# A transformer layer with routed experts on one Trainium2 core: w1 split on chip, its products as three fp32r products, one gate and one mixed tile moved

## The chip, the cores and the metric

One core of one Trainium2 chip. The metric is the device time of one execution in microseconds; the kernel before takes 229.08 us (median of three runs, 228.32 to 229.12).

## The reference, cut to what matters

```python
h = patches(x) @ W.T + b                                  # 32 images x 36 patches = 1152 tokens, 768 -> 256
h = layernorm(h + attention(h))                           # 16 heads, causal, sigmoid in place of softmax
xf = h.reshape(-1, 256)                                   # feed-forward: 8 experts, two a token, and a shared one
scores = softmax(xf @ gate_w.T)                           # [1152, 8]
_, idx = top_k(scores + gate_b, 2)
rw = zeros.at[token, idx].add(scores at idx)
he = silu((einsum('td,edh->teh', xf, w1) + b1) * (einsum('td,edh->teh', xf, w3) + b3))   # 8 x 256 x 352
y = einsum('te,ted->td', rw, einsum('teh,ehd->ted', he, w2) + b2)
z = expert(xf, sw1, sb1, sw3, sb3, sw2, sb2)
out = layernorm(h + y + z)
```

All inputs and the output are float32.

## The kernel before

The program is written engine by engine: each engine runs its own list in order, and waits on semaphores for the others. It has these stages.

Embedding (0 to 26 us): the patches come in four chunks of 288 tokens. ScalarE writes the rounded part (`patch_hi`, `w_hi`, type fp32r) and VectorE the rest (`patch_lo`, `w_lo`, fp32r); TensorE makes each product as three fp32r products, rest x rounded, rounded x rounded, rounded x rest (`products`, L1067). ScalarE's `keep_hT` (L558) writes the result.

Attention (26 to 65 us): 16 tiles of 72 tokens. TensorE's order for tile t is `scores(t + 1)` (L1102, L1109), `to_tokens(t + 1)` (L1119), `attend(t)` (L1134), with `z_transpose`, `h1_transpose` (L1151) and `logits` of a finished tile of 128 tokens between them. ScalarE does `sigmoid(t)` (L571, two instructions a tile); `attend(t)` waits for it. GpSimd makes the inverse deviation of the first layer norm (L476, L479), which VectorE's `normalise` and then `h1_transpose` wait for, and four later blocks of queries (L493).

Routing and shared expert (65 to 98 us): nine `shared_up` units of TensorE (L1233) each pass ScalarE (`shared_up1`, L623), VectorE (`shared_gate`, L907) and ScalarE (`shared_silu`, L631). Between them VectorE works out which token goes to which slot (`find_slots`, `positions` L955, `find_tokens` L960), TensorE gathers token numbers (`slot_tokens`, L1291), and six `shared_down` (L1252) are kept by VectorE (`keep_shared`, L913).

Routed experts (98 to 205 us): R = 25 tiles of 128 tokens, one expert each. TensorE's step r is `up(r)` (L1185: x times w1 and x times w3 of the tile's expert, 2 x 2 products of 128x128 by 352 columns, addressed by a register), `x_transpose(r + 1)` (L1172), `hid_transpose(r - 1)` (L1194), `down(r - 2)` (L1207). ScalarE's step is `keep_xT(r + 1)` (L659), `keep_hidT(r - 1)` (L671, L673), `silu(r)` (L665); VectorE's is `gate(r)` (two adds L881, one product L889) and `keep_y(r - 2)` (L896); GpSimd issues the gather of x (L510) and the scatter of y (L518). Five pairs of diagonal matrices (L687) are made by ScalarE in the first steps.

The end (205 to 226.5 us): y comes back in nine loads (L421). Tiles in `MIXED` (0, 1, 3, 5) are combined by VectorE (`combine`, L1028, two instructions, then the statistics L1035, L1037); the five tiles in `SUMMED` are summed by TensorE (`begin_sum` L1371, `add_shared` L1260, `end_sum` L1376), and VectorE makes only their statistics. `BATCHES` (0-2, 3-5, 6-7, 8) go through GpSimd (L536, L539, and for the first two L545, L548), then ScalarE (L708) or VectorE (L1042), then out.

SyncE issues the loads: patches, then the shared expert's weights, then w1 of all eight experts; w3 and w2 follow one by one as attention goes on (`wait_ge(av_done, ...)`).

## Time and profile before

| | |
|---|---|
| time, median of three runs | 229.08 us (228.32 to 229.12) |
| the profiled execution, its own time | 228.27 us |
| its span in the profile | 226.5 us |
| TensorE matmuls busy | 211.3 us (93%), 1778 records |
| VectorE busy | 119.3 us (53%) |
| ScalarE busy | 92.3 us (41%) |
| GpSimd busy | 78.4 us (35%) |

The profile covers one execution. Busy time of TensorE counts the modelled end of each matmul, so the distance from the start of one record to the start of the next says what one costs in a row of them. The chain of waits is followed back from the last instruction.

### The profile page before, as it was taken

What the parts mean: (1) busy time and instruction counts of PE and PEld (TensorE: products, weight loads), DVE (VectorE), ACT (ScalarE), POOL (GpSimd) and SP (SyncE); (2) the same over time, 40 slices, a digit from 0 to 9 for tenths busy, and PEclk for the clock granted to TensorE, in tenths of its full rate; (3) what the DMA queues carried; (4) which work ended last, traced back from release to release, by engine and by line L of the source; (5) the groups of instructions that cost most, each with busy time, mean ns of one, the idle gap of its engine ahead of it and who ended that gap; (6) DMA issues with size and microseconds to landing.
All of it is one profiled execution on the core that took longest, in us unless ns stands there. A gap on an engine that the chain in (4) does not pass through costs nothing.

```text
span 226.5 us, 5427 instructions
## 1 busy us (share of the span) xinstructions
PE 211.3 (93%) x1778; PEld 158.9 (70%) x1779; DVE 119.3 (53%) x343; ACT 92.3 (41%) x206; POOL 78.4 (35%) x116
## 2 busy tenths in 40 slices
PE   7989999998999989999999999999999999999850
PEld 7989876776765547666777777777777777787640
DVE  2889345354459798525535535435435435441782
ACT  4863476566741631216444324324324324321031
POOL 7700117661120001231453454444444443241061
PEclk9999999999999999999999999999999999999996
DMA  6999746554468900110122122122121231011934
GB/s 207 359 368 325 241 132 187 158 175 130 132 211 241 366 31 3 46 46 23 49 71 69 49 67 69 51 65 69 57 69 59 56 80 50 23 46 54 346 135 140
DMA packets 20102, 28.63 MB, mean 126 GB/s; under 512 B 2002, under 2 KB 16563, under 8 KB 20083
## 3 DMA queue, kind: packets, MB, share of 16 engines
q1 hardware_dynamic: 17684, 21.82, 30.0%
q0 software_dynamic: 2400, 6.56, 9.5%
q8 instruction: 12, 0.20, 0.3%
q14 instruction: 6, 0.05, 0.1%
HBM read 22.74 MB, written 5.64 MB: 125 GB/s over the span
## 4 chain that ended last, share of the span: by engine, by line
PE 45%; DVE 4%; DMA 2%; POOL 1%; issue 1%; ACT 0%; DVEq 0%
PE ps_lo L1185 24%; PE ps_hi L1207 14%; PE ps_hi L1194 3%; PE ps_hi L1172 2%; DVE hT_acc L1028 2%; DMA gath<-y_rows 1%; DMA y_rows<-yb,dest 1%; DVE stats L1035 1%; POOL rstd L539 1%; DVE hT_acc L1042 0%; PE ps_lo L1371 0%; DVE mv L1037 0%; ACT diag L687 0%; DVE work L889 0%; DVEq L69 0%
## 5 line engine op out<-in xcount | busy, mean ns | idle before, releaser
L1185 PE MATMUL ps_lo<-w,xT 128*128 x200 | 63.2, 459 | 0.3 <-ACT xT L659 0.3
L881 DVE TENSOR_TENSOR work<-ps_lo,scratch 128x352 f32<-128x352 f32 x50 | 23.9, 520 | 51.0 <-PE ps_lo L1185 51.0
L1185 PEld LDWEIGHTS ps_lo<-w,xT 128*128 128x128 f32 x200 | 37.7, 190 | 17.9 <-issue 0.6
L510 POOL DMA_INDIRECT gath<-h_rows,idx x25 | 24.4, 976 | 63.6 <-PE ps_hi L1172 41.6
L1207 PE MATMUL ps_hi<-w2s,hidT 128*128 x150 | 36.4, 380 | 0.0
L518 POOL DMA_INDIRECT y_rows<-yb,dest x25 | 24.7, 986 | 26.1 <-DVE yb L896 26.1
L1207 PEld LDWEIGHTS ps_hi<-w2s,hidT 128*128 128x128 f32 x150 | 26.8, 191 | 2.6
L659 ACT ACTIVATE xT<-ps_hi 128x256 f32<-128x256 f32 x25 | 9.6, 382 | 46.7 <-PE ps_hi L1172 46.7
L1233 PE MATMUL ps_lo<-h1T,w 128*128 128x384 f32 (+1 forms) x72 | 25.6, 495 | 1.1 <-DVE work L907 1.1
L571 ACT ACTIVATE scratch<-ps_lo 36x576 f32<-36x576 f32 x32 | 20.6, 644 | 11.9 <-PE ps_lo L1109 11.5
L665 ACT ACTIVATE work<-work 128x352 f32<-128x352 f32 x25 | 12.4, 497 | 19.1 <-DVE work L889 19.1
L1233 PEld LDWEIGHTS ps_lo<-h1T,w 128*128 128x128 f32 (+1 forms) x72 | 12.3, 181 | 9.5 <-issue 3.0
L889 DVE TENSOR_TENSOR work<-work 128x352 f32<-128x352 f32 x25 | 13.1, 525 | 3.3 <-DVE work L881 1.9
L896 DVE COPY yb<-ps_hi 128x256 f32<-128x256 f32 x25 | 10.6, 425 | 7.0 <-PE ps_hi L1207 7.0
L781 DVE TENSOR_TENSOR scratch<-ps_hi,small_t 128x128 f32<-128x128 f32 x32 | 7.7, 282 | 10.0 <-PE ps_hi L1119 10.0
L1194 PE MATMUL ps_hi<-ident,work 128*128 128x128 f32 (+1 forms) x75 | 12.3, 273 | 0.0
L623 ACT ACTIVATE work<-ps_lo,small_t 128x384 f32<-128x384 f32 (+1 forms) x9 | 5.2, 578 | 16.9 <-PE ps_lo L1233 16.8
L1134 PE MATMUL ps_hi<-scratch 128*32 128x72 f32 x512 | 11.3, 229 | 0.1
L1172 PEld LDWEIGHTS ps_hi<-ident,gath 128*128 128x128 f32 x50 | 7.0, 140 | 6.2 <-issue 3.6
L671 ACT ACTIVATE hidT<-ps_hi 128x256 f32<-128x256 f32 x25 | 9.6, 383 | 3.8 <-PE ps_hi L1194 3.4
L1109 PE MATMUL ps_lo<-scratch,hT_acc 64*36 64x144 f32 x256 | 10.5, 283 | 0.0
L1134 PEld LDWEIGHTS ps_hi<-scratch 128*32 128x32 f32 x512 | 8.6, 110 | 2.8 <-issue 2.8
(182 smaller groups left out, 322.7 us busy)
## 6 DMA issues: line engine op xcount, KB each, us to landing
w<-in_w SPq DMA_DIRECT2D x16, 352.0 KB
scratch<-in_b SPq DMA_DIRECT2D x2, 1408.0 KB, 9.0
gath<-y_rows SPq DMA_DIRECT2D x9, 256.0 KB, 4.5
w2s<-in_w SPq DMA_DIRECT2D x8, 256.0 KB
gath<-in_wp_T SPq DMA_DIRECT2D x2, 864.0 KB, 8.0
gath<-in_wp_T SPq DMA_DIRECT2D x6, 272.0 KB, 4.2
h_rows<-resid SPq DMA_DIRECT2D x9, 128.0 KB, 2.1
gath<-in_wp_T SPq DMA_DIRECT2D x6, 144.0 KB, 4.5
```

The costliest lines, as they stand in the source:

```text
L510: nc.gpsimd.indirect_dma_start(out=xg[:, r % 2, :], out_offset=None, in_=h1_dram, in_offset=bass.IndirectOffsetOnAxis(ap=idx[:, r:r + 1], ...
L518: nc.gpsimd.indirect_dma_start(out=y_dram, out_offset=bass.IndirectOffsetOnAxis(ap=dest[:, r:r + 1], axis=0), in_=yb[:, r % 2, :], in_offs ...
L571: nc.scalar.activation(att[u][keys, :, queries].rearrange("k (p x) q -> k p x q", p=PAIRS), ps_lo[keys, PAIRS * u:PAIRS * (u + 1), 0:C * H ...
L665: nc.scalar.activation(hid[:, u, :], gated[:, u, :], ACT.Silu).then_inc(hid_ready, 1)
L881: v.tensor_tensor(dst, ps_lo[:, u * 2 + i, 0:HID], b13[:, bass.ds(e * H2 + i * HID, HID)], ALU.add).then_inc(done, 1)
L889: v.tensor_tensor(gated[:, u, :], up1, up3, ALU.mult).then_inc(gated_ready, 1)
L1134: last = mm(ps_hi[32 * g:32 * g + 32, 0, c * TT:(c + 1) * TT], vt[u][:, h * 32:(h + 1) * 32], att[u][:, (p * C + c) * HPP + a, :], start=( ...
L1172: last = nc.tensor.transpose(ps_hi[:, 0, c * P:(c + 1) * P], xg[:, u, c * P:(c + 1) * P], ident[:, :])
L1185: last = mm(ps_lo[:, u * 2 + i, 0:HID], xT[:, u, c * P:(c + 1) * P], w13[:, c, bass.ds(e * H2 + i * HID, HID)], start=(c == 0), stop=(c == ...
L1194: last = nc.tensor.transpose(ps_hi[0:m, 1, j * P:(j + 1) * P], hid[:, u, s:s + m], ident[:, :])
L1207: last = mm(routed_y_bank(r), hidT[0:m, u, j, :], w2s[0:m, j, bass.ds(e * D, D)], start=(j == 0), stop=(j == NHC - 1))
L1233: last = mm(ps_lo[0:rows, 2 * u + j, 0:GT], w13[:, c, at:at + rows], h1T[:, c, g * GT:(g + 1) * GT], start=(c == 0), stop=(c == C - 1))
```

## The change

Eight expert matrices w1 are loaded right behind the patches (ahead of the shared expert's weights), into a tile of their own, with a semaphore each. ScalarE writes their rounded parts (`w1_hi`, fp32r, over the patches' space), five in the embedding stage and three behind the sigmoids of attention tiles 0 to 2. GpSimd writes the rests (`w1_lo`, in the place of w1) in 16 pieces of 128x352, eight ahead of its first inverse deviation, eight at tiles 4 to 6. In the routed steps ScalarE writes `x_hi` behind `xT`, VectorE writes `x_lo` between the adds and the product of `gate`, and `up` makes the w3 product first (fp32, two products of 352 columns) and then the w1 product as three fp32r products (six of 352 columns). `shared_gate(4)` moves ahead of `positions(0)`, and `MIXED` goes from (0, 1, 3, 5) to (0, 1, 4). The routing's scratch space moves, and `keep_shared(5)` goes ahead of the first routed step.

```diff
-    MIXED = (0, 1, 3, 5)
+    MIXED = (0, 1, 4)
...
-            banks = [ps_hi[:, 2], ps_lo[:, 0], ps_lo[:, 1], ps_hi[:, 1], ps_hi[:, 0]]
+            banks = [ps_hi[:, 2], ps_lo[:, 0], ps_lo[:, 1], ps_hi[:, 1], ps_hi[:, 0], ps_hi[:, 3]]
...
-            load_up(SH, 0, sw1, shared_loaded)
-            load_up(SH, 1, sw3, shared_loaded)
+            for e in range(E):
+                load_up(w1s[:, e * C * HID:(e + 1) * C * HID].rearrange("p (c n) -> p c n", c=C), w1[e], w1_loaded[e])
+            load_up(sw13[:, :, 0:HID], sw1, shared_loaded)
+            load_up(sw13[:, :, HID:H2], sw3, shared_loaded)
...
-            for e in range(E):
-                load_up(e, 0, w1[e], weights_loaded)
...
+            def rest_of_w1(i):
+                at = slice(i * HID, (i + 1) * HID)
+                pool.wait_ge(w1_hi_ready, i // C + 1)
+                nc.gpsimd.tensor_tensor(w1_lo[:, at], w1s[:, at], w1_hi[:, at], ALU.subtract).then_inc(w1_lo_ready, 1)
+
             LATER = {0: (2, 0), 1: (2, 1), 2: (3, 0), 3: (3, 1)}
+            RESTS = {4: range(8, 10), 5: range(10, 13), 6: range(13, 16)}
+            pool.wait_ge(q_ready, 2 * C * HPP)
+            for i in range(8):
+                rest_of_w1(i)
             for n in range(NT):
                 inverse_deviation(n)
                 if n in LATER:
                     later_queries(*LATER[n])
+                for i in RESTS.get(n, ()):
+                    rest_of_w1(i)
...
+            W1_EARLY = 5
+
+            def round_w1(e):
+                act.wait_ge(w1_loaded[e], 16)
+                at = slice(e * C * HID, (e + 1) * C * HID)
+                nc.scalar.activation(w1_hi[:, at], w1s[:, at], ACT.Copy).then_inc(w1_hi_ready, 1)
...
+                if n == len(CHUNKS) - 1:
+                    act.wait_ge(lo_ready, split_count(n, 1))
+                    for e in range(2):
+                        round_w1(e)
                 keep_hT(n - 1)
+                if n == len(CHUNKS) - 1:
+                    act.wait_ge(lo_ready, split_count(n, 1))
+                    for e in range(2, W1_EARLY):
+                        round_w1(e)
             keep_hT(len(CHUNKS) - 1)
             act.wait_ge(att_cleared, 2)
             for t in range(NA):
                 sigmoid(t)
+                if t < E - W1_EARLY:
+                    round_w1(W1_EARLY + t)
...
                 nc.scalar.activation(xT[:, u, :], ps_hi[:, 0, 0:C * P], ACT.Copy).then_inc(xT_ready, 1)
+                act.wait_ge(xT_ready, r + 1)
+                nc.scalar.activation(x_hi[:, u, :], xT[:, u, :], ACT.Copy).then_inc(x_hi_ready, 1)
...
+            def keep_rest_of_x(r, u):
+                dve.wait_ge(x_hi_ready, r + 1)
+                v.tensor_tensor(x_lo[:, u, :], ps_hi[:, 0, 0:C * P], x_hi[:, u, :],
+                                ALU.subtract).then_inc(x_lo_ready, 1)
...
                                     ALU.add).then_inc(done, 1)
+                if not isinstance(r, int) or 1 <= r < R - 1:
+                    keep_rest_of_x(r + 1, 1 - u)
                 dve.wait_ge(up1_ready, r + 1)
...
             find_slots()
+            shared_gate(4)
             positions(0)
-            shared_gate(4)
             positions(1)
...
                     pe.wait_ge(xT_ready, r)
+                    pe.wait_ge(x_lo_ready, r)
...
-                for i in range(2):
-                    for c in range(C):
-                        last = mm(ps_lo[:, u * 2 + i, 0:HID], xT[:, u, c * P:(c + 1) * P],
-                                  w13[:, c, bass.ds(e * H2 + i * HID, HID)], start=(c == 0), stop=(c == C - 1))
+                for c in range(C):
+                    mm(ps_lo[:, u * 2 + 1, 0:HID], xT[:, u, c * P:(c + 1) * P],
+                       w3s[:, c, bass.ds(e * HID, HID)], start=(c == 0), stop=(c == C - 1))
+                pe.wait_ge(x_hi_ready, r + 1)
+                for c in range(C):
+                    mm(ps_lo[:, u * 2, 0:HID], x_hi[:, u, c * P:(c + 1) * P],
+                       w1_lo[:, bass.ds(e * C * HID + c * HID, HID)], start=(c == 0), stop=False)
+                    mm(ps_lo[:, u * 2, 0:HID], x_hi[:, u, c * P:(c + 1) * P],
+                       w1_hi[:, bass.ds(e * C * HID + c * HID, HID)], start=False, stop=False)
+                pe.wait_ge(x_lo_ready, r + 1)
+                for c in range(C):
+                    last = mm(ps_lo[:, u * 2, 0:HID], x_lo[:, u, c * P:(c + 1) * P],
+                              w1_hi[:, bass.ds(e * C * HID + c * HID, HID)], start=False, stop=(c == C - 1))
                 last.then_inc(mm1_done, 1)
```

## Rows read from the trace of the kernel before

**Rows 1.** Windows: stretch, length, busy PE, PEld, DVE, ACT, POOL; PEclk, DMA share, GB/s

```profile
105.00:200.00 95.00, 95.00 (x430) 71.17 (x429) 42.59 (x90) 34.26 (x99) 41.11 (x42) 1.00 0.20 60
```

**Rows 2.** Page, part 2: GB/s moved in each of 40 slices of 5.66 us

```profile
GB/s 207 359 368 325 241 132 187 158 175 130 132 211 241 366 31 3 46 46 23 49 71 69 49 67 69 51 65 69 57 69 59 56 80 50 23 46 54 346 135 140
```

**Rows 3.** The chain in order of time, one routed step: start, us, what

```profile
112.57 2.37 PE ps_lo L1185 x8
114.94 0.22 PE ps_hi L1172 x2
115.16 0.33 PE ps_hi L1194 x3
115.48 1.30 PE ps_hi L1207 x6
```

**Rows 4.** Groups by line and shape: count, busy us, mean ns, idle before and releaser

```profile
L1185 PE MATMUL ps_lo<-w,xT 128*128 x200 | 63.2, 459 | 0.3 <-ACT xT L659 0.3
L1067 PE MATMUL ps_hi<-patch_hi,first_hi 128*128 128x288 f32 x24 | 7.1, 296 | 0.0
```

**Rows 5.** Timeline of TensorE, embedding, first and last of a run of 28 products

```profile
21.97 0.30 PE L1067 MATMUL ps_hi<-patch_hi,first_lo 128*128 128x288 f32 x1
...
25.52 0.29 PE L1067 MATMUL ps_hi<-patch_hi,first_lo 128*128 128x288 f32 x1
```

**Rows 6.** Groups by line and shape: the nearest rows for the operations that are added

```profile
L493 POOL TENSOR_TENSOR scratch<-hT_acc,sel_qk 128x1152 f32<-128x1152 f32 x4 | 8.5, 2118 | 0.0
L896 DVE COPY yb<-ps_hi 128x256 f32<-128x256 f32 x25 | 10.6, 425 | 7.0 <-PE ps_hi L1207 7.0
L659 ACT ACTIVATE xT<-ps_hi 128x256 f32<-128x256 f32 x25 | 9.6, 382 | 46.7 <-PE ps_hi L1172 46.7
L604 ACT ACTIVATE patch_hi<-gath 128x864 fp32r<-128x864 f32 x2 | 1.7, 922 | 0.0
L476 POOL TENSOR_TENSOR var_eps<-mv,eps 128x1 f32<-128x1 f32 x9 | 1.7, 192 | 25.2 <-DVE mv L799 25.2
```

**Rows 7.** Timeline, end of the embedding and first attention tiles

```profile
24.93 0.50 ACT L558 ACTIVATE hT_acc<-ps_hi,small_t 128x288 f32<-128x288 f32 x1 [3.06 <-PE ps_hi L1067]
...
26.39 0.73 POOL L485 MEMSET gath<- 1x768 f32 x1
...
26.94 2.65 ACT L571 ACTIVATE scratch<-ps_lo 36x576 f32<-36x576 f32 x4 [0.33 <-PE ps_lo L1109]
...
33.24 0.19 POOL L476 TENSOR_TENSOR var_eps<-mv,eps 128x1 f32<-128x1 f32 x1 [6.12 <-DVE mv L799]
...
33.81 0.71 PE L1134 MATMUL ps_hi<-scratch 128*32 128x72 f32 x32
...
34.91 0.44 PE L1151 MATMUL ps_hi<-ident,resid 128*128 128x128 f32 x2 [0.39 <-DVE resid L803]
```

**Rows 8.** Timeline, the gate that is moved and what follows

```profile
82.42 1.55 DVE L955 TENSOR_SCALAR gath<-iota_b,lo_f 128x128 bf16<-128x128 bf16 x9
...
83.89 0.61 DVE L907 SCALAR_TENSOR_TENSOR work<-ps_lo,small_t,work 128x384 f32<-128x384 f32 x1
...
84.55 2.85 PE L1233 MATMUL ps_lo<-h1T,w 128*128 128x384 f32 x8 [0.80 <-DVE work L907]
...
88.09 0.23 DVE L960 CAST found<-ps_hi 128x75 int32<-128x75 f32 x1 [0.73 <-PE ps_hi L1291]
```

**Rows 9.** Timeline, third routed tile: the only wait of its kind

```profile
103.88 2.63 PE L1185 MATMUL ps_lo<-w,xT 128*128 x8 [0.33 <-ACT xT L659]
```

**Rows 10.** Timeline of the end, VectorE and TensorE

```profile
212.51 1.01 DVE L1028 SCALAR_TENSOR_TENSOR hT_acc<-gath,rw,hT_acc 128x256 f32<-128x256 f32 x2
...
214.12 0.40 DVE L1035 BATCH_NORM_STATS2 stats<-ps_hi 128x6 f32<-128x256 f32 x1
...
214.54 1.13 PE L1376 MATMUL ps_lo<-gath,diag 128*128 128x256 f32 x4 [1.12 <-DMA gath<-y_rows]
...
214.66 1.00 DVE L1028 SCALAR_TENSOR_TENSOR hT_acc<-gath,rw,hT_acc 128x256 f32<-128x256 f32 x2
```

More of the change, by code:

```diff
@@ L137, in vit_layer @@
         sel_qk = sb("sel_qk", [P, C, HPP])
-        w13 = sb("w13", [P, C, NE * H2])
-        w2s = sb("w2s", [P, NHC, NE * D])
-        hT_acc = sb("hT_acc", [P, C * TOK // IMG * PL])
-        hT = hT_acc[:, :].rearrange("p (c t) -> p c t", c=C)
-        hT_images = hT_acc[:, :].rearrange("p (c i s) -> p c i s", c=C, s=PL)
-        acc = hT_acc[:, 0:NT * D].rearrange("p (t d) -> p t d", t=NT)
-        WP = D + TOK
-        gath = sb("gath", [P, KC * WP])
-        wp = gath[:, :].rearrange("p (k t) -> p k t", k=KC)
+        WN = E * C * HID
+        sw13 = sb("sw13", [P, C, H2])
+        w3s = sb("w3s", [P, C, E * HID])
+        with ExitStack() as early:
+            w1s = early.enter_context(nc.sbuf_tensor("w1s", [P, WN], F32))
+        w1_lo = sb("w1_lo", [P, WN], F32R)
+        w2s = sb("w2s", [P, NHC, NE * D])
+        HTN = C * TOK // IMG * PL
+        with ExitStack() as early:
+            hT_all = early.enter_context(nc.sbuf_tensor("hT_all", [P, HTN], F32))
+        hT = hT_all[:, :].rearrange("p (c t) -> p c t", c=C)
+        hT_images = hT_all[:, :].rearrange("p (c i s) -> p c i s", c=C, s=PL)
+        acc = sb("acc", [P, NT, D])
+        x_hi = sb("x_hi", [P, 2, C * P], F32R)
+        x_lo = sb("x_lo", [P, 2, C * P], F32R)
+        sb("rest_of_hT", [P, HTN - NT * D - 4 * C * P])
+        WP = D + TOK
+        with ExitStack() as early:
+            wp = early.enter_context(nc.sbuf_tensor("wp", [P, KC, WP], F32))
+        with ExitStack() as late:
+            yg = late.enter_context(nc.sbuf_tensor("yg", [P, NT, TOP, D], F32))
+        w1_hi = sb("w1_hi", [P, WN], F32R)
+        xg = sb("xg", [P, 2, D])
+        hsT = sb("hsT", [P, 2, NHC, GT])
         patch = wp[:, :, D:WP]
-        xg = gath[:, 0:2 * D].rearrange("p (u d) -> p u d", u=2)
-        hsT = gath[:, TOP * NT * D:TOP * NT * D + 2 * NHC * GT].rearrange("p (u m t) -> p u m t", u=2, m=NHC)
-        yg = gath[:, 0:TOP * NT * D].rearrange("p (t k d) -> p t k d", t=NT, k=TOP)
         QN = C * HPP * CH
@@ L157, in vit_layer @@
         VN = NH * 32
-        BN = max(2 * (QN + AN + VN), E * H2)
+        BN = 2 * (QN + AN + VN)
         scratch = sb("scratch", [P, BN])
@@ L177, in vit_layer @@
         nmr2 = sb("nmr2", [P, NT])
-        route_at = [0]
+        route_at = [E * H2]
         def route_f(n):
             route_at[0] += n
-            return gath[:, route_at[0] - n:route_at[0]]
+            return scratch[:, route_at[0] - n:route_at[0]]
         lg = sb("lg", [P, NT, E])
@@ L237, in vit_layer @@
         shared_loaded = sem("shared_loaded")
+        w1_loaded = [sem(f"w1_loaded{e}") for e in range(E)]
+        w1_hi_ready = sem("w1_hi_ready")
+        w1_lo_ready = sem("w1_lo_ready")
+        x_hi_ready = sem("x_hi_ready")
+        x_lo_ready = sem("x_lo_ready")
         weights_loaded = sem("weights_loaded")
@@ L381, in _, with load_up @@
             full_rows = (HID // P) * P
-            def load_up(e, i, w, done):
-                sp.dma_start(w13[:, :, e * H2 + i * HID:e * H2 + (i + 1) * HID],
-                             w.rearrange("(c p) n -> p c n", p=P)).then_inc(done, 16)
+            def load_up(at, w, done):
+                sp.dma_start(at, w.rearrange("(c p) n -> p c n", p=P)).then_inc(done, 16)
             def load_down(e, d, done):
@@ L1006, in _ @@
             keep_shared(4)
+            keep_rest_of_x(0, 0)
+            keep_shared(5)
+            keep_rest_of_x(1, 1)
             dve.wait_ge(eid_ready, 1)
@@ L1009, in _ @@
             step(0, 0)
-            keep_shared(5)
             for r in range(1, LOOP0):
@@ L1201, in down @@
                     pe.wait_ge(xT_ready, R)
+                    pe.wait_ge(x_lo_ready, R)
                 elif isinstance(r, int) and r == R - 1:
@@ L1230, in shared_up @@
                 for j in halves:
-                    at = SH * H2 + j * HID + s
+                    at = j * HID + s
                     for c in range(C):
-                        last = mm(ps_lo[0:rows, 2 * u + j, 0:GT], w13[:, c, at:at + rows],
+                        last = mm(ps_lo[0:rows, 2 * u + j, 0:GT], sw13[:, c, at:at + rows],
                                   h1T[:, c, g * GT:(g + 1) * GT], start=(c == 0), stop=(c == C - 1))
@@ L1353, in _ @@
             x_transpose(1, 1)
-            pe.wait_ge(weights_loaded, 16 * (4 * E + 1))
+            pe.wait_ge(weights_loaded, 16 * (3 * E + 1))
+            pe.wait_ge(w1_lo_ready, C * E)
             up(0, 0)
@@ L1386, in _ @@
             shared_up(UNITS - 1)
+            begin_sum(SF)
+            pe.wait_ge(y_ready, SF + R - 1)
             begin_sum(SF + 1)
-            pe.wait_ge(y_ready, SF + R - 1)
+            pe.wait_ge(y_ready, SF + R)
             begin_sum(SF + 2)
```

4 lines of the change are left out of this document (2 added, 2 removed).

## The prediction

> **What bounds the kernel now.** I read the chain of waits first. From the third routed tile to the end of the routed stage it is TensorE alone, and one step repeats: up 2.37 us, x transpose 0.22, hidden transpose 0.33, down 1.30 [rows 3], 4.21 us from one up to the next, with no idle piece between. The windows view says the same of the stretch from 105 to 200 us: TensorE is busy in all 95 us at full granted clock (1.00, that is 2.4 GHz), while VectorE has 42.6 us, ScalarE 34.3 and GpSimd 41.1 [rows 1]. So time taken out of a TensorE step comes off the end, as long as no other chain grows to the 4 us of a step. Then I read the groups by shape for the price of each kind of product, and last the timelines of the three places outside the loop that the change touches: the first attention tiles, the moved gate, and the end, where the chain leaves TensorE and runs down VectorE's combine and statistics [rows 10].
>
> **The routed products.** Up has 200 records [rows 4], 8 for each of 25 tiles: each fp32 product of 352 columns is two records. Eight in 2.37 us [rows 3] make 0.296 us a record. After the change w3 keeps four, 1.18 us, and w1's four are replaced by six fp32r products of 352 columns. What one of those costs no row shows; the nearest is the embedding's, 288 columns, one record a product [rows 4]. From 21.97 to 25.52 us lie 27 starts of such products [rows 5]: 3.55 / 27 = 0.1315 us each. The fp32 record passes 352 columns twice in 0.296 us, 0.42 ns a column and pass, so 288 columns once would be 0.121 us: the fp32r product is 10.5 ns above its columns. What these are is the open term. If they are a floor from the weight load, which 352 columns cover, a product costs its columns, 352 x 0.42 = 0.148 us; if they are fixed, 0.159; if they grow with the columns, 352/288 x 0.1315 = 0.161. I take the middle of the first two, 0.1535. Up is then 1.184 + 6 x 0.1535 = 2.105 us, 0.262 less than 2.367, and 25 tiles give **-6.55 us** (bounds: 0.148 gives -7.4, 0.161 gives -5.4).
>
> Beside it, the Trainium skill's "TensorE: Matmul & The Clock Gate", section "Back-to-back issue gap", gives the gap of a warm product as its columns over 2.4 GHz plus about 2.5 ns. For 288 columns that is 122.5 ns where the trace has 131.5 [rows 5], so it leaves the disputed nanoseconds out; for 352 it would say 149 ns, and the sum would be 0.7 us lower than mine.
>
> Two new waits stand inside up, on x_hi and on x_lo. Their chain, counted from the end of up(r): x transpose and its drain about 0.45 us, xT 0.38, x_hi another 0.38 (priced as xT [rows 6]), so x_hi at 1.25. VectorE's two adds take about 1 us, then x_lo, priced at 0.43 as the copy of y [rows 6], runs from about 1.25 to 1.7. TensorE starts up(r + 1) at 0.22 + 0.33 + 1.30 = 1.85 [rows 3], asks for x_hi after the w3 product at 3.03 and for x_lo at 3.65. So both are early, by nearly 2 us. Queued behind x_lo on VectorE is gate's product, and behind x_hi on ScalarE keep_hidT and silu; silu(r) ends near 2.8 and hid_transpose(r) wants it at 1.85 + 2.1 + 0.22 = 4.2. The cover is 1.4 us; if it were gone, each microsecond over would be paid 25 times. Per step VectorE gets 0.43 more and ScalarE 0.38 more; by the window's 22.6 steps [rows 1] they then work 2.3 and 1.9 us of 3.95. GpSimd gets nothing here. These cost nothing.
>
> **Splitting w1 in the embedding stage.** The eight loads move ahead of the shared weights in SyncE's one queue. Patches, W and the small inputs are about 4.5 MB; five w1 add 1.8 MB, and at the rates of the first four slices (5.3 MB in three, then 325 GB/s [rows 2]) the fifth lands near 20 us. The shared weights come some 8 us later than now, still by 27 us, and are first read beyond 60 us. ScalarE rounds 128x704 at 704/864 of 0.92 us [rows 6], 0.75 us each. Two stand ahead of keep_hT(2), whose readers come in attention; three, 2.25 us, stand ahead of keep_hT(3), before which ScalarE now idles 3.06 us [rows 7]. Nothing on TensorE waits: 0, up to +0.5 if the loads come late.
>
> **In the first attention tiles** ScalarE has no such cover. Sigmoids 0 to 3 are 4 x 1.32 us from 26.94 on [rows 7], with three roundings between them: the fourth ends at 26.94 + 5.3 + 2.25 = 34.5, and attend(3), which waits for it, starts at 33.81 now [rows 7]: 0.7 us late. Part of it is absorbed, for h1_transpose behind it waits 0.39 us for VectorE's normalise today [rows 7]; what stays is the delay of attend(1) and attend(2), which shift normalise's chain itself. I take **+0.4 us** (0.2 to 0.8).
>
> GpSimd makes eight rests from 27.1 us, behind its memset [rows 7], and the first inverse deviation wants it at 33.24. By elements its product of 1152 in 2.12 us [rows 6] gives 0.65 us for 352, and with the 0.19 us of a one-element operation as start-up (0.19 + 352 x 1.67 ns) 0.78: done at 32.3 to 33.3. It is a tie at the upper price. I take 0; each 0.1 us more for a rest costs 0.8 us once, since normalise(0) and h1_transpose(0) stand behind it and TensorE is in order. Taken at 0.9 it is +1 us, my upper end. The other eight lie in gaps of over 4 us between deviations, and TensorE asks for them near 98 us.
>
> Beside it, the Trainium skill's "GPSIMD Engine Reference", section "Elementwise — side-by-side cycle accounting", gives a two-input elementwise operation about 2.6 cycles an element at 1.2 GHz: 0.76 us for 352, an estimate from that page. Its "measured" 4497 ns for 2048 elements would give 0.77. By it the rests end at 33.2 us; the trace's rows of 1.84 ns an element are below its 2.2.
>
> **The moved gate.** Now VectorE does positions(0), 1.5 us, then gate(4), and TensorE's shared_up(6) waits 0.80 us for that gate at 84.55 [rows 8]. With the gate first it is done near 83.0, before shared_down(0) ends streaming at about 83.6, so shared_up(6) starts there: 0.95 us earlier. What was moved past is the position work, 0.6 us later in its first half and equal in its second; slot_tokens follows shared_up(6), at 86.2, when the second half is just done (86.0). VectorE waits 0.73 us for it today at 88.09 [rows 8], so the token numbers come about 0.7 us earlier too, and the gathers with them. **-0.95 us** (-0.6 if position work decides).
>
> **Start of the loop.** up(2) waits 0.33 us for xT behind the diagonals of ScalarE [rows 9]; since up is shorter and that chain is not, some of it grows: **+0.1**. A sixth pair of diagonals, 0.7 us, falls behind tile 3 with 0.6 us of slack or more.
>
> **The end.** A mixed tile costs VectorE 214.12 - 212.51 = 1.61 us, a summed one 214.66 - 214.12 = 0.54 [rows 10]. Four mixed become three: **-1.07 us**. The new sums need their y: TensorE's end_sum(4) waited for it until 214.54 [rows 10], tile 3 lands about 1 us sooner and its sum is done by 214.3, when VectorE comes at 214.66; tile 4, now mixed, is wanted at 215.2. Tile 8 is last and TensorE has one sum more, 0.9 us, but it would still be ready near the 219 at which VectorE now comes. Lower end -0.5 if TensorE is late there.
>
> **Sum:** -6.55 + 0.4 - 0.95 + 0.1 - 1.07 = -8.07 us. The profiled execution took 228.27, so 220.2; the median of the three runs shown lies 0.8 above that, the lowest at it. I put half of the distance on: 220.6.
>
> **The rivals.** (1) The fp32r product is as cheap as its columns (0.148) or as dear as 0.161: 219.8 or 221.8; inside my range. (2) **Mode changes or register addresses open bubbles on TensorE:** in the embedding all products are of one kind with fixed addresses, while up changes from fp32 to fp32r and back, each of eight products with an address from a register. Today four such products run without a bubble [rows 3], which speaks against it; changes of kind never occur in the loop. At 0.1 us a step it costs 2.5 us: 223.1. (3) **GpSimd late:** at 1.1 us a rest, eight end at 35.9, 2.6 us behind the deviation: 223.2. Against it are both rows of its price. (4) **Slower than before:** an fp32r product of 352 register-addressed columns costs the 0.296 us of an fp32 record. Then up is 10 x 0.296 = 2.96 us, +0.59 a step, +14.8 where the forecast has -6.55: about 242. It decides from 0.197 us a product, where w1's six cost what its four records do (4 x 0.296 / 6); with the other gains, slower comes from 0.21. The rows have 0.1315 for 288 columns [rows 5], far from it. (5) The gain of the loop is right but VectorE and ScalarE decide: excluded by the cover above unless x_lo takes over 1.8 us.
>
> **How the numbers follow.** The forecast with its bounds (1) holds 0.72, bubbles 0.13, GpSimd late 0.09, slower 0.05, and 0.01 for no change by accident of these. The range 219.1 to 223.6 takes in the forecast's own bounds (-9.2 to -6.0 us) and cases 2 and 3. About 0.5% is what a measurement of this kernel can tell from no change. Faster 0.94, same 0.01, slower 0.05.
>
> **What would show it.** In the loop: up's fp32r records 0.15 us apart, step period 3.95 us, no idle piece for x_hi or x_lo on TensorE. In attention: a wait of attend(3) for the sigmoid of about 0.5 us, and GpSimd's eighth rest ending before 33.4. At 84 us no wait for gate(4). At the end, three combines and VectorE's last statistics about 1 us sooner after the first y lands. Wrong would be: a period above 4.1 us, or h1_transpose(0) waiting over a microsecond.

## The result and the profile after

| | before | after |
|---|---|---|
| median of the runs | 229.1 us (228.32 to 229.78) | 223.8 us (222.85 to 224.02) |
| ratio, 95% interval | | 0.9762 [0.9735, 0.9789] |
| span of the profiled execution | 226.5 us | 221.9 us |
| instructions | 5427 | 5675 |

Faster by 5.3 us, where the forecast had 8.5 less than the median before and its range ended 0.2 us short of the measured time. The forecast was wrong in size. The sign and the mechanism of the loop were right; four terms of the sum came out smaller in gain or larger in cost than forecast, and a fifth cost, 0.78 us for a register read, stood in none of its terms.

The windows view of the kernel after (columns as in [rows 1]), then its chain of waits in order of time: the up of the third routed tile, and one later step up to the up behind it (start, us, what):

```profile
105.00:200.00 95.00, 95.00 (x500) 80.71 (x499) 51.27 (x117) 43.37 (x128) 43.49 (x45) 1.00 0.20 61
```

```profile
104.64 1.45 PE ps_lo L1240 x4
...
112.89 1.19 PE ps_lo L1240 x4
114.08 0.16 PE ps_lo L1244
...
114.72 0.33 PE ps_lo L1250 x2
115.04 0.22 PE ps_hi L1228 x2
115.26 0.33 PE ps_hi L1259 x3
115.59 1.30 PE ps_hi L1273 x6
116.89 1.18 PE ps_lo L1240 x4
```

TensorE still fills the stretch at full granted clock (1.00, 2.4 GHz), and the step has the shape forecast: no idle piece for x_hi or x_lo. Against [rows 3], up is 115.04 - 112.89 = 2.15 us instead of 2.37, and the rest is unchanged. The step is 116.89 - 112.89 = 4.00 us. Of the 2.15, the four records of w3 take 114.08 - 112.89 = 1.19 and the six fp32r products 0.96, so 0.160 us each. From the start of the third up to that of the last, 22 steps, it was (196.67 - 103.88) / 22 = 4.218 (TensorE's timeline before) and is (192.62 - 104.64) / 22 = 3.999: 0.219 us a step less.

The groups by line and shape give the new operations (columns as in [rows 4]):

```profile
L517 POOL TENSOR_TENSOR w_lo<-w1s,w_hi 128x352 fp32r<-128x352 f32 x16 | 14.5, 940 | 0.1
L616 ACT ACTIVATE w_hi<-w1s 128x704 fp32r<-128x704 f32 x8 | 6.0, 786 | 1.4 <-DVE patch_lo L772 1.4
L705 ACT ACTIVATE x_hi<-xT 128x256 fp32r<-128x256 f32 x25 | 10.4, 418 | 0.8
L923 DVE TENSOR_TENSOR x_lo<-ps_hi,x_hi 128x256 fp32r<-128x256 f32 x25 | 10.6, 425 | 2.0 <-ACT x_hi L705 1.7
```

The timeline after (start, us, engine, operation, wait ahead of it), in the order of the prediction's terms: the first attention tiles, the gate, the first routed tiles, the end.

```profile
30.81 0.71 PE L1189 MATMUL ps_hi<-scratch 128*32 128x72 f32 x32 [0.35 <-ACT scratch L598]
...
34.60 0.19 POOL L492 TENSOR_TENSOR var_eps<-mv,eps 128x1 f32<-128x1 f32 x1
...
35.11 0.71 PE L1189 MATMUL ps_hi<-scratch 128*32 128x72 f32 x32 [0.21 <-ACT scratch L598]
...
36.08 0.44 PE L1206 MATMUL ps_hi<-ident,resid 128*128 128x128 f32 x2 [0.25 <-DVE resid L849]
...
84.75 1.45 PE L1299 MATMUL ps_lo<-h1T,sw 128*128 128x384 f32 x4
...
97.98 0.38 PE L1228 MATMUL ps_hi<-ident,xg 128*128 128x128 f32 x2
...
98.98 0.85 PE L1240 MATMUL ps_lo<-w3s,xT 128*128 x2 [0.62 <-ACT xT L703]
...
212.04 1.13 PE L1443 MATMUL ps_lo<-yg,diag 128*128 128x256 f32 x4 [1.27 <-DMA yg<-y_rows]
213.01 2.75 PE L1443 MATMUL ps_hi<-yg,diag 128*128 128x256 f32 x12
...
214.07 0.43 DVE L1090 BATCH_NORM_STATS2 stats<-ps_hi 128x6 f32<-128x256 f32 x1 [0.21 <-PE ps_hi L1443]
```

- **First attention tiles.** GpSimd's first deviation, at 33.24 with an idle time of 6.12 us ahead of it in [rows 7], starts at 34.60 with none: the eight rests stand before it. Attend(1) and attend(3) wait for their sigmoid. From the first mask product of attention (26.01 us before, 26.26 after) to h1_transpose(0) it was 34.91 - 26.01 = 8.90 us [rows 7] and is 36.08 - 26.26 = 9.82: +0.92.
- **Gate.** The 0.80 us wait of [rows 8] is gone. Shared_up(6) starts at 84.75, 0.20 later than before, on a clock that is 0.25 + 0.92 = 1.17 us late: a gain of 0.97.
- **First routed tile.** Up(0) starts 1.00 us after x_transpose(1). Before, the two starts were 97.89 and 98.11, 0.22 apart. These 0.78 us stood nowhere in the forecast.
- **Start of the loop.** From up(0) to the last up it was 98.56 us and is 93.64. Twenty-four steps at 0.219 less are 5.26, so 0.34 were lost. Some 0.22 of it went to the tile at 104.64, whose up still waits for xT as in [rows 9]: from up(1) to it, it is 104.64 - 101.23 = 3.41 us, and was 3.40. The other 0.1 is in up(0), which takes 2.25 us from its start to that of up(1), and 2.15 in kernel 5, where it does not wait.
- **End.** VectorE now waits about 0.2 us ahead of five of the six summed tiles, for TensorE's sum, and TensorE for y [rows 10]. From the last up to the end of the span it was 29.83 us and is 29.28: -0.55, of which -0.22 is that up itself.

These close: +0.25 (where the embedding ended), +0.92, -0.97, then +0.67 to up(0) = 0.78 less 0.1 gained between gate and up(0), then -4.92 and -0.55 make -4.6, the difference of the spans. The 0.25 is the run's: over the traces of all these kernels but kernel 1's the first mask product starts between 25.39 and 26.78 us, and both ends belong to versions of the kernel after.

### The profile page after: what moved, and what is told of

Its sections match the earlier page's. It is cut to its first block, busy times and chain, and to the rows that moved or that the text cites. A ratio compares the mean times of both kernels' runs of the same rounds, so it can differ in the third digit from the quotient of the medians.

```text
span 221.9 us, 5675 instructions
## 1 busy us (share of the span) xinstructions
PE 207.6 (94%) x1834; PEld 166.1 (75%) x1835; DVE 126.6 (57%) x366; ACT 106.5 (48%) x241; POOL 92.3 (42%) x132
## 4 chain that ended last, share of the span: by engine, by line
PE 68%; issue 9%; POOL 9%; DVE 6%; DMA 4%; ACT 1%; SPq 1%; DVEq 0%; POOLq 0%
PE ps_hi L1273 15%; PE ps_lo L1240 14%; PE ps_lo L1299 6%; PE ps_hi L1318 4%; PE ps_lo L1250 4%; PE ps_lo L1244 4%; PE ps_lo L1246 4%; PE ps_hi L1259 4%; POOL w_lo L517 3%; DMA yg<-y_rows 3%; PE ps_hi L1189 3%; PE ps_lo L1164 2%; PE ps_hi L1228 2%; PE ps_hi L1174 2%; PE ps_hi L1215 2%
## 5 line engine op out<-in xcount | busy, mean ns | idle before, releaser
L537 POOL DMA_INDIRECT xg<-h_rows,idx x25 | 24.4, 976 | 58.7 <-PE ps_hi L1228 37.6
L1240 PE MATMUL ps_lo<-w3s,xT 128*128 x100 | 33.9, 460 | 1.0 <-ACT xT L703 1.0
L1299 PE MATMUL ps_lo<-h1T,sw 128*128 128x384 f32 (+1 forms) x72 | 25.5, 493 | 0.3 <-DVE work L960 0.3
L1240 PEld LDWEIGHTS ps_lo<-w3s,xT 128*128 128x128 f32 x100 | 18.7, 189 | 8.1 <-issue 1.5
L1244 PE MATMUL ps_lo<-w_lo,x_hi 128*128 x50 | 22.8, 457 | 0.0
L1299 PEld LDWEIGHTS ps_lo<-h1T,sw 128*128 128x128 f32 (+1 forms) x72 | 12.4, 181 | 8.4 <-issue 3.0
L1246 PE MATMUL ps_lo<-w_hi,x_hi 128*128 x50 | 16.0, 321 | 0.0
L517 POOL TENSOR_TENSOR w_lo<-w1s,w_hi 128x352 fp32r<-128x352 f32 x16 | 14.5, 940 | 0.1
L949 DVE COPY yb<-ps_hi 128x256 f32<-128x256 f32 x25 | 10.5, 422 | 3.5 <-PE ps_hi L1273 3.4
L1250 PE MATMUL ps_lo<-w_hi,x_lo 128*128 x50 | 12.2, 324 | 0.0
```

Source lines behind the costliest of these rows:

```text
L517: nc.gpsimd.tensor_tensor(w1_lo[:, at], w1s[:, at], w1_hi[:, at], ALU.subtract).then_inc(w1_lo_ready, 1)
L537: nc.gpsimd.indirect_dma_start(out=xg[:, r % 2, :], out_offset=None, in_=h1_dram, in_offset=bass.IndirectOffsetOnAxis(ap=idx[:, r:r + 1], ...
L1240: mm(ps_lo[:, u * 2 + 1, 0:HID], xT[:, u, c * P:(c + 1) * P], w3s[:, c, bass.ds(e * HID, HID)], start=(c == 0), stop=(c == C - 1))
L1244: mm(ps_lo[:, u * 2, 0:HID], x_hi[:, u, c * P:(c + 1) * P], w1_lo[:, bass.ds(e * C * HID + c * HID, HID)], start=(c == 0), stop=False)
L1246: mm(ps_lo[:, u * 2, 0:HID], x_hi[:, u, c * P:(c + 1) * P], w1_hi[:, bass.ds(e * C * HID + c * HID, HID)], start=False, stop=False)
L1250: last = mm(ps_lo[:, u * 2, 0:HID], x_lo[:, u, c * P:(c + 1) * P], w1_hi[:, bass.ds(e * C * HID + c * HID, HID)], start=False, stop=(c == ...
```

## The experiments

**1. What an fp32r product costs by its columns, and beside an fp32 one.** On the kernel before, added to TensorE's stream at the end of the embedding (one run, 244.95 us, with the added products in it):

```diff
+            for n in (128, 256, 288, 352, 448, 512):
+                for i in range(10):
+                    mm(ps_lo[:, 3, 0:n], w_hi[:, i % KC, 0:P], first_hi[:, i % KC, 0:n], start=True, stop=True)
+            pe.wait_ge(hT_ready, C * len(CHUNKS))
             pe.wait_ge(consts_ready, 1)
+            for i in range(6):
+                mm(ps_lo[:, 3, 0:352], ident[:, :], hT[:, 0, 0:352], start=True, stop=True)
+                mm(ps_lo[:, 3, 0:352], w_hi[:, i % KC, 0:P], first_hi[:, i % KC, 0:352], start=True, stop=True)
```

> The kernel before, with 60 extra fp32r products (10 each of 128, 256, 288, 352, 448 and 512 columns) and then six pairs of an fp32 and an fp32r product of 352 columns put in front of scores(0); nothing reads them. Fixed surcharge: start to start 0.064, 0.118, 0.132, 0.159, 0.199, 0.226 us (columns at 0.42 ns and 10.5 ns each). Surcharge that grows with the columns: 0.058, 0.117, 0.132, 0.161, 0.205, 0.234. Floor of the weight load: 0.132 for 128, 256 and 288, then the columns alone, 0.148 for 352. If a change of kind opens a bubble, a pair costs more than 0.592 plus the product's own price of the 352 block; if not, exactly that.

TensorE's timeline of that kernel, two of the 352 column products seven apart, and the alternating pairs:

```profile
30.08 0.49 PE L1303 MATMUL ps_lo<-first_hi 128*128 128x352 f32 x2
...
31.23 0.65 PE L1303 MATMUL ps_lo<-first_hi 128*128 128x352 f32 x3
...
36.79 0.75 PE L1307 MATMUL ps_lo<-hT_acc,ident 128*128 128x352 f32 x2
37.11 0.59 PE L1308 MATMUL ps_lo<-first_hi 128*128 128x352 f32 x1
37.54 0.75 PE L1307 MATMUL ps_lo<-hT_acc,ident 128*128 128x352 f32 x2
```

(31.23 - 30.08) / 7 = 0.164 us. From the start of one to the start of the next, over each run of ten, against the columns at 0.42 ns each as in the prediction:

| columns | 128 | 256 | 288 | 352 | 448 | 512 |
|---|---|---|---|---|---|---|
| us a product | 0.111 | 0.120 | 0.133 | 0.163 | 0.204 | 0.229 |
| over its columns, ns | 57 | 12 | 12 | 15 | 16 | 14 |

The floor of 0.132 us is excluded: 128 and 256 columns go below it, and 352 columns pay a surcharge. Only at 128 columns is something dearer than the fixed surcharge, 0.111 us for 0.064; one width does not say what. From 256 on the surcharge is 12 to 16 ns. That is nearer to the fixed one than to the one that grows: at 512 columns the first expects 0.226 us, the second 0.234, and it is 0.229. At 352 the two lie 2 ns apart. The 10.5 ns of the embedding's 288 columns are this surcharge. A pair takes 0.75 us, which is 0.592 for the fp32 product (two records of 0.296) and 0.160 for the fp32r one: a change of kind opens no bubble.

**2 to 4. Who delays the first attention tiles.** Three kernels from the one after: only six rests ahead of the first deviation (the seventh and eighth moved to later gaps); the three roundings between sigmoids moved behind sigmoids 6, 8 and 10; both.

```diff
-            RESTS = {4: range(8, 10), 5: range(10, 13), 6: range(13, 16)}
+            RESTS = {4: range(6, 9), 5: range(9, 13), 6: range(13, 16)}
...
-            for i in range(8):
+            for i in range(6):
                 rest_of_w1(i)
```

> The changed kernel with six rests of w1 ahead of GpSimd's first inverse deviation in place of eight (the two go to tiles 4 and 5). Theory GpSimd (eight rests of 0.9 us hold the first deviation, and h1_transpose(0) with it, by about 0.9 us, and nothing else is late there): h1_transpose(0) starts 0.9 us earlier and the kernel is 0.9 us faster than the changed one. Theory ScalarE (the three roundings hold attend(3) by as much): only 0.3 to 0.4 us earlier, since attend(3) then decides. Theory neither: no change.

```diff
-                if t < E - W1_EARLY:
-                    round_w1(W1_EARLY + t)
+                if t in (6, 8, 10):
+                    round_w1(W1_EARLY + (t - 6) // 2)
```

> The changed kernel with the three roundings of attention tiles 0, 1, 2 put behind the sigmoids of tiles 6, 8, 10, where ScalarE idles over a microsecond. Theory ScalarE alone: 0.7 us faster than the changed kernel. Theory that GpSimd and ScalarE are both late and cover each other: 0 to 0.3 us, since GpSimd's rests still hold the first deviation.

> Both edits at once. Theory that they cover each other: 0.9 to 1.0 us faster than the changed kernel, more than the sum of the two alone, with h1_transpose(0) as long behind the end of the embedding as in the kernel before (8.9 us from the first mask product to it). Theory that something else holds the attention stage: less than 0.5 us.

The stretch is read from the first mask product to h1_transpose(0); each ratio is to executions of the kernel before taken beside it.

| kernel | mask to h1_transpose(0), us | median us | ratio to before [95%] |
|---|---|---|---|
| before | 8.90 | 229.1 | |
| after | 9.82 | 223.8 | 0.9762 [0.9735, 0.9789] |
| six rests first | 9.54 | 223.47 | 0.9744 [0.9716, 0.9772] |
| roundings late | 9.84 | 223.78 | 0.977 [0.9741, 0.9799] |
| both | 8.91 | 223.28 | 0.9725 [0.9686, 0.9764] |

The totals lie within each other's intervals; the stretch in the trace tells them apart. It is one trace a kernel, but it repeats: the kernels below that leave this stretch as before have 8.90 and 8.91 us (7 and 6), and kernel 5, which leaves it as after, has 9.83. With the rests mended, what ScalarE's roundings cost alone is left: 0.64 us (9.54 - 8.90). With the roundings mended it is GpSimd's rests alone: 0.94 (9.84 - 8.90). Both together cost 0.92: two causes that cover each other, so mending one gives 0.28 or nothing and mending both gives all of it. The timelines show which releases what, with the roundings late:

```profile
34.35 0.21 POOL L492 TENSOR_TENSOR var_eps<-mv,eps 128x1 f32<-128x1 f32 x1
...
35.85 0.44 PE L1206 MATMUL ps_hi<-ident,resid 128*128 128x128 f32 x2 [1.32 <-DVE resid L849]
```

and with six rests first:

```profile
33.96 0.19 POOL L492 TENSOR_TENSOR var_eps<-mv,eps 128x1 f32<-128x1 f32 x1 [0.97 <-DVE mv L845]
...
35.22 0.71 PE L1189 MATMUL ps_hi<-scratch 128*32 128x72 f32 x32 [0.35 <-ACT scratch L598]
```

In the first GpSimd comes straight from its rests and TensorE waits 1.32 us for the normalise behind them. In the second GpSimd waits for VectorE and TensorE for the sigmoid.

**5. Expert 0's register read ahead of x_transpose(1).** In both kernels up(r) begins with a register load of its expert's number, by which its weights are addressed. X_transpose(1) in front of up(0) waited for xT(0), and in the kernel after it waits for x_lo(0) as well. TensorE's instruction stream stops there, and the load of up(0) begins only behind it. The load before, then VectorE's x_lo(0) in the timeline after, then the rows of the load after (of a load: duration ns min/median/max, start of first and last):

```profile
L1177 PEldq TENSOR_LOAD <-eid x2: 318/405/492, 96.7 to 98.3; - x2
...
97.12 0.42 DVE L923 TENSOR_TENSOR x_lo<-ps_hi,x_hi 128x256 fp32r<-128x256 f32 x1 [0.66 <-ACT x_hi L705]
...
L1233 PEldq TENSOR_LOAD <-eid x2: 315/406/497, 97.8 to 99.6; - x2
L1233 PEldq FUSED_REGOPS  x1: 165/165/165, 98.5 to 98.5; - x1
L1233 PEldq SEQ_ASSERT  x1: 28/28/28, 98.7 to 98.7; - x1
```

Before, xT(0) was written by 96.54 and the load began at 96.7, with shared_down(5) still to run beside it. After, x_lo(0) is written by 97.54 and the load begins at 97.8. Load, arithmetic and range check run from 97.8 to 98.7, beside a transpose of 0.22 us, and up(0) comes at 98.98. The profile names xT as the releaser of up(0), but xT(0) had long been there (96.63). The edit:

```diff
             shared_down(5)
+            first = pe.value_load(eid[0:1, bass.ds(0, 1)], min_val=0, max_val=E - 1)
             x_transpose(1, 1)
...
-            up(0, 0)
+            up(0, 0, first)
```

> The changed kernel with the register load of the first routed tile's expert number put ahead of x_transpose(1), so ahead of its new wait for x_lo. Theory that this wait stops TensorE's sequencer, so that the load and the address work behind it are no longer covered by shared_down(5): up(0) starts right behind x_transpose(1), 0.5 to 0.8 us earlier than in the changed kernel, and the kernel is 0.3 to 0.8 us faster. Rival (up(0) waits for something that comes late, x or the weights): up(0) starts as late as before the edit.

```profile
97.82 0.38 PE L1228 MATMUL ps_hi<-ident,xg 128*128 128x128 f32 x2
98.04 0.76 PE L1241 MATMUL ps_lo<-w3s,xT 128*128 x2
```

The starts are 0.22 us apart again. Median 222.26 us, ratio 0.971 [0.9679, 0.9742]. From the first mask product to up(0) it is 71.93 us against 72.72 after. The trace's 0.78 us is the size of the effect; the 1.5 us between the medians holds the spread of the runs besides.

**6 and 7. The end alone, the gate alone,** each on the kernel before. The first makes (0, 1, 4) the mixed tiles, with the PSUM half and the begin_sum that the sixth sum needs. The second is

```diff
-            positions(0)
             shared_gate(4)
+            positions(0)
```

> The kernel before with MIXED = (0, 1, 4) and the order of sums that goes with it, nothing else. Prediction's term: 1.07 us faster. Rival (VectorE now waits for TensorE's sums, which wait for y): 0.2 to 0.5 us faster, with waits of 0.2 us ahead of each of VectorE's statistics.

> The kernel before with shared_gate(4) ahead of positions(0), nothing else. Prediction's term: shared_up(6) has no wait, and the kernel is 0.95 us faster. Rival (the new waits further on take it back): up(0) starts less than 0.5 us earlier.

The end alone: 228.51 us, 0.9978 [0.9961, 0.9995], so -0.5 us with an interval of -0.9 to -0.1 (12 executions against 23). Its timeline of VectorE and TensorE:

```profile
213.36 1.13 PE L1376 MATMUL ps_hi<-gath,diag 128*128 128x256 f32 x4 [0.73 <-DMA gath<-y_rows]
...
214.52 0.43 DVE L1035 BATCH_NORM_STATS2 stats<-ps_hi 128x6 f32<-128x256 f32 x1 [0.60 <-PE ps_hi L1376]
```

VectorE has less to do and waits instead: 0.60 us ahead of the first summed tile and 0.2 ahead of three others. TensorE's first sum starts when its y lands, and takes its 1.13 us. Behind it a sum comes every 0.86 us (three in a row go from 213.01 in the timeline after, and VectorE's statistics of tiles 6 to 8 lie 0.87 apart) against VectorE's 0.54 for a summed tile [rows 10]. From VectorE's first combine to its last statistics it is 9.17 us in this trace and 8.57 in that of the kernel before, so here all of the 1.07 us saved on VectorE is given back and 0.6 more. That the kernel is 0.5 us faster is timed; where that gain lies, this trace does not show. The stretch moves with the landing of y: over the kept traces with three mixed tiles it is 8.33 to 9.34 us.

The gate alone: 227.72 us, 0.996 [0.9932, 0.9987], -0.9 us by the ratio (interval -1.6 to -0.3). From the first mask product to up(0) it is 71.03 us against 72.10: -1.07.

**8. The mends together:** six rests, late roundings and the early register read.

> The changed kernel with six early rests, late roundings and the early register load together. If the three causes are right and separate: 1.3 to 1.8 us faster than the changed kernel, about 222.2 us, and a ratio to the kernel before of 0.970. If the first two were noise between executions: under 0.8 us faster.

221.97 us, 0.9693 [0.9666, 0.9719]. From the mask to h1_transpose(0) it is 8.91 us and to up(0) 71.02, 1.70 less than after's 72.72, which is 0.92 + 0.78.

**9. With the diagonals spread over the lead-in as well:**

```diff
             for r in range(LOOP0):
                 step(r, r % 2)
-                diagonals(r)
-            for j in range(LOOP0, len(SUMMED)):
+                for j in ((), (0,), (1, 2), (3, 4))[r]:
+                    diagonals(j)
+            for j in range(5, len(SUMMED)):
                 diagonals(j)
```

> The version with the three mends together (six rests and three roundings moved behind the first attention tile, expert 0's register read ahead) and one more edit: the diagonals of gathered tiles 0 to 5 are no longer issued on TensorE's stream between the lead-in steps as the last instruction of each step, but spread (none behind step 0, tile 0's behind step 1, tiles 1 and 2 behind step 2, and so on). Theory A (the 0.39 us that up(2) waits for its rounded tokens comes from ScalarE standing in front of them with other work of the lead-in): the wait shrinks, mean step of the loop stays 4.00 us, whole kernel 221.6 us, 0.3 us below the three mends. Theory B (the wait is the chain x_transpose, ScalarE copy, itself too long for the lead-in's short steps): the wait stays at 0.3 to 0.4 us and the time at 222.0 us.

(These diagonals are ScalarE's, 0.68 us for a pair; that text puts them in TensorE's stream by mistake.) 221.6 us, 0.9689 [0.9664, 0.9714]: not to be told from kernel 8. The chain of kernel 8, from up(1) to up(2):

```profile
99.40 1.18 PE ps_lo L1241 x4
...
101.56 0.68 ACT diag L733 x2
102.24 0.27 ACT xT L703
...
102.65 1.45 PE ps_lo L1241 x4
```

and of kernel 9:

```profile
99.06 1.18 PE ps_lo L1242 x4
...
101.92 0.32 issue
102.23 1.45 PE ps_lo L1242 x4
```

The wait behind the diagonals is gone, and yet up(1) to up(2) is 3.17 us instead of 3.25. What holds up(2) now is 0.32 us in which TensorE waited for nothing that the profile shows. Its register load begins at 101.4 us and its check ends at 101.9, behind hid_transpose(0), whose wait for silu(0) stops the stream: the cause of kernel 5 in a second place, covered by the diagonals until now.

**10. The second register read ahead as well:**

```diff
+            third = pe.value_load(eid[0:1, bass.ds(2, 1)], min_val=0, max_val=E - 1)
             x_transpose(2, 0)
             hid_transpose(0, 0)
             for r in range(2, LOOP0):
-                step(r, r % 2)
+                step(r, r % 2, third if r == 2 else None)
```

> The version with the three mends and the spread diagonals, and expert 2's register for up(2) read ahead of x_transpose(2) instead of behind hid_transpose(0), which waits for silu(0) and so stops TensorE's instruction stream. In the run before this one that load, its arithmetic and check ran from 101.4 to 101.9 us and up(2) started at 102.23, 0.32 us after the hidden transpose, with xT done before. Theory A (this register read is the second cost of the same kind, and the 0.34 us at the start of the loop): the 0.32 us of issue ahead of up(2) go, up(1) to up(2) is 2.8 to 2.9 us instead of 3.17, and the kernel 0.3 us faster, 221.3 us. Theory B (xT(2) itself, drained at 101.84, is what TensorE waits for): the gap shrinks to about 0.1 us of the 0.32 at most, or stays with ScalarE named as its end, and the time stays at 221.6 us.

```profile
99.89 1.18 PE ps_lo L1242 x4
...
102.75 0.06 issue
102.81 1.45 PE ps_lo L1242 x4
```

Up(1) to up(2) is 2.92 us and 0.06 of the 0.32 us is left: theory A. Up(2) now starts 0.14 us behind the end of xT(2); it was 0.39 in kernel 9, so xT(2) was not what held it there. 221.52 us, ratio 0.9655 [0.9622, 0.9687]. The median moved by 0.1, less than kernels 9 and 10 can be told apart by; the 0.25 us stands in the trace.

**11. What makes a rest cost 0.94 us: its length or its output.** In the kernel after, the first eight rests in other pieces, once with fp32r output and once with fp32:

```diff
-            for i in range(8):
-                rest_of_w1(i)
+            at = 0
+            for plain in (False, True):
+                for n, incs in ((HID, 1), (HID // 2, 0), (HID // 2, 1), (2 * HID, 2)):
+                    rest_wide(at, n, plain, incs)
+                    at += n
```

> The kernel after with its first eight rests on GpSimd cut otherwise: once with fp32r output and once with plain fp32 output, in pieces of 352, 176, 176 and 704 columns. The 0.94 us of a 352 column rest is 0.75 us over the 0.19 us of a 128x1 instruction. Theory A (the price goes by the element): 176 columns take 0.56 us, 704 columns 1.69 us, the same for either output. Theory B (fp32r output is dear on GpSimd): the plain fp32 pieces of 352 take about 0.78 us, which is what the 1.67 ns an element of the 128x1152 products give. Theory C (a fixed cost of over half a microsecond comes with reading two full operands): 176 columns take over 0.75 us and 704 under 1.4 us. Whole kernel 223 to 224 us by each.

Its groups by line and shape:

```profile
L525 POOL TENSOR_TENSOR w_lo<-w1s,w_hi 128x704 f32<-128x704 f32 x1 | 1.7, 1695 | 0.0
L525 POOL TENSOR_TENSOR w_lo<-w1s,w_hi 128x704 fp32r<-128x704 f32 x1 | 1.7, 1683 | 0.0
...
L525 POOL TENSOR_TENSOR w_lo<-w1s,w_hi 128x176 fp32r<-128x176 f32 x2 | 1.1, 566 | 0.0
...
L525 POOL TENSOR_TENSOR w_lo<-w1s,w_hi 128x352 f32<-128x352 f32 x1 | 0.9, 938 | 0.0
L525 POOL TENSOR_TENSOR w_lo<-w1s,w_hi 128x352 fp32r<-128x352 f32 x1 | 0.9, 937 | 0.1
```

0.566, 0.937 and 1.683 us for 176, 352 and 704 columns: theory A. The price is 2.12 ns an element ((1.683 - 0.566) / 528) with 0.19 us in front, and the kind of output does not matter. But that is not the 1.67 ns of the 1152 element product. One run, 224.39 us.

**12. Or its operands.** The first four rests replaced by other operations on 352 columns; the helper gives each its operands, repeated or whole. The rests of experts 0 and 1 are then not made, and the output is wrong by that:

```diff
-            for i in range(8):
+            for i, how in enumerate([(ALU.mult, False, False), (ALU.subtract, True, False), (ALU.subtract, False, True),
+                                     (ALU.mult, True, True)]):
+                rest_like(i, *how)
+            for i in range(4, 8):
                 rest_of_w1(i)
```

> The kernel after with the first four of the rests on GpSimd replaced by other operations on 352 columns, so that expert 0's and 1's w1 are wrong: a product of two full operands; a subtraction whose first operand repeats 88 columns four times; a subtraction whose second operand repeats one value over each 88 columns; a product with both operands repeated. Theory A (a repeated operand is what makes the 1152 column product cheap, 1.67 ns a column against 2.12): the first takes 0.94 us, one or both of the next two about 0.80 us, the fourth 0.78 us. Theory B (product against subtraction): the first and the fourth take 0.78 us, the two subtractions 0.94. Theory C (neither; the price a column falls with the length): all four 0.94 us.

GpSimd's timeline, the four in this order:

```profile
26.59 0.93 POOL L534 TENSOR_TENSOR w_lo<-w1s,w_hi 128x352 fp32r<-128x352 f32 x1
27.48 0.90 POOL L534 TENSOR_TENSOR w_lo<-w_hi 128x352 fp32r<-128x352 f32 x1
28.34 0.78 POOL L534 TENSOR_TENSOR w_lo<-w1s,w_hi 128x352 fp32r<-128x352 f32 x1
29.07 0.78 POOL L534 TENSOR_TENSOR w_lo<-w_hi 128x352 fp32r<-128x352 f32 x1
```

A product of two whole operands costs what the subtraction does (0.93). With the second operand one value over each 88 columns it is 0.78 us, exactly what the forecast's slope gives, and the product of [rows 6] has such an operand: the factor of sel_qk, one for each run of columns. Theory A; repeating 88 different columns saves only 0.03. One run, 223.14 us.

## Why the forecast missed

| term | forecast | measured | from |
|---|---|---|---|
| routed products | -6.55 | -5.48 | 25 x 0.219, both traces |
| first attention tiles, GpSimd and ScalarE | +0.4 | +0.92 | traces; kernels 2 to 4 |
| moved gate | -0.95 | -0.97 to -1.07 | traces; kernel 7 |
| register read behind the new wait | 0 | +0.78 | traces; kernel 5 |
| start of the loop | +0.1 | +0.34, of it 0.1 in up(0) behind its wait | traces; kernels 5, 9, 10 |
| end | -1.07 | -0.33 (trace after), -0.5 (timed) | trace; kernel 6 |
| sum | -8.07 | about -4.8 | by the medians -5.3, by the interval -4.8 to -6.1 |

Another 0.4 us of the distance is no term of the sum: it was put on 228.67, half-way between the profiled execution and the median, and from the median before, 229.1, the same sum gives 221.0.

**The routed products** were the largest miss, 1.1 us, and a mis-sized term. The mechanism held: TensorE alone bounds the step, x_hi and x_lo are early (0.418 and 0.425 us measured, 0.38 and 0.43 taken), and VectorE's and ScalarE's extra work costs nothing. The step that failed is "I take the middle of the first two, 0.1535". The 10.5 ns over the columns had two readings there, a floor from the weight load that 352 columns would cover, and a fixed surcharge. The middle of two exclusive mechanisms is a value that neither gives. Kernel 1 excludes the floor and is nearer to the fixed one, 12 to 16 ns from 256 columns up, and the loop has 0.160 us. The fixed reading, 0.159, would have given -5.7 and the bound of 0.161 gave -5.4; the 25 steps have -5.48.

The Trainium skill's "TensorE: Matmul & The Clock Gate", section "Back-to-back issue gap", has columns over 2.4 GHz plus 2.5 ns as the gap of a single, isolated product; an estimate from it is 149 ns for 352 columns. The forecast set this beside products in a row, for which the same section names a smaller spacing, about 131 ns at 512 columns. The runs have 160 ns at 352 columns in the loop, 163 in a row of their own and 229 at 512, above either, and the measurement decides: going by the 149 ns would have made the miss larger by 0.7 us.

**GpSimd's rests** were taken at nothing because "it is a tie at the upper price", 0.78 us. A rest takes 0.940. The forecast also said what follows at 0.9, +1 us, and that is what the stretch shows when ScalarE is mended alone (0.94). So the mechanism was right, and the price was taken from a row with another kind of second operand (kernel 12).

The Trainium skill's "GPSIMD Engine Reference", section "Elementwise — side-by-side cycle accounting", has 2.6 cycles an element at 1.2 GHz, by an estimate from it 2.17 ns. The slope of kernel 11 is 2.12 ns, so that rule and the runs agree by the element; the 0.19 us that kernel 11's three lengths leave in front of the elements comes on top.

**ScalarE's roundings** in attention cost 0.64 us alone, inside the 0.2 to 0.8 given and above the +0.4 taken; a rounding is 0.786 us where 0.75 stood. Since rests and roundings delay the same product, their costs are not to be added, and the 0.92 us is about the larger one.

**The register read** is what the forecast left out. Its text counts two new waits inside up, and found their data early by nearly 2 us, which is right in the loop. The change has a third, ahead of x_transpose, for the x_lo of the tile before, and the text is silent on it. Nor did it ask what stands behind a waiting instruction in TensorE's own instruction stream. In the lead-in that wait comes when x_lo(0) is only just being made, and the scalar work behind it (0.9 us) lost its cover. Kernel 5 gives it back. This is what took the time out of the range: the dear ends that the forecast itself named, -5.4 in the loop, +1 in attention (the larger of its two delays) and -0.5 at the end, with its -0.95 and +0.1, make -5.75, or 222.9 us, and 0.78 more is 223.7.

**The gate** came as forecast. **The end** gave about the lower end, -0.5, and TensorE is late there, which is the reason named with it ("if TensorE is late there"). The step of the forecast that failed is that all of VectorE's 1.07 us comes off the end. The part that tile 3's sum "is done by 214.3" rested on y landing as early as in the one trace of before; in the trace after, VectorE's statistics of tile 3 wait 0.22 us for that sum. There TensorE's first sum starts 4.07 us behind the issue of the first load of y; it starts at 4.85 in the trace after and at 5.35 in kernel 6, where it waits for y both times. In the fourteen kept traces it starts at 4.07 to 5.82, so the one trace of before that the forecast could read was the earliest of all. **Start of the loop:** the direction held, 0.34 instead of 0.1. The forecast named ScalarE's diagonals ahead of xT. Spreading them takes 0.08 us off this stretch (3.25 to 3.17), and the register read that stood behind them 0.25 more (to 2.92).

Of the rivals, (1) in its dear half is what happened in the loop. (3) happened in part: the rests were late at 0.94 us each, not at 1.1. (2) is excluded: no bubble in the pairs of kernel 1 nor in the chain. (4) and (5) are excluded by the 0.160 us and by a chain without idle pieces.

**What stays open** is the end. TensorE's first sum moves between 4.45 and 5.70 us behind the issue of y among traces of the same tail, and no kernel here holds that landing fixed, so the -0.33 of one trace and the timed -0.5 are not told apart, nor is it shown where the gain lies.

## What to carry to other kernels

Where one number has two exclusive explanations, take one of them by its reasons, or the dear one, and keep the other as a rival; a mean of both is wrong in either case and is multiplied by the trip count. A new wait is priced twice: once for its data, and once for what stands behind it in the same engine's instruction stream, register loads included; these belong ahead of the wait. A landing that one trace shows can be its luck: a term that rests on it wants more than one trace. Two delays that meet at one instruction cost their larger one, so mending either alone shows little, and only the pair shows the gain: here all mends together make 221.5 us of 223.8.
